# Attention scores in one 64-row product, and each key tile's values in two halves

## The edit

The second stack goes. One stack now holds 62 rows of products (six groups of eight, then one more pairing of eight rows and one cut to six, `LOW`) and, in rows 62 and 63, the two rows of the maximum, for which the keys are filled with -1. So the scores of a half are two products of 64 rows, and the maxima use the first 62 rows. The six rows that are left in the last group hold six of a head's eight channels; the remaining small products aren't computed. The values of a key tile are issued in two halves of 256 columns: the first half after the second half of scores of the next key tile, the second half after the first scores of the tile behind that. The first and the last key tile of a head are issued whole. The whole of the key stacks is now filled ahead of the loads, the stack of the first head before those of the others.

```diff
-MAIN = 2 * PAIRED + 2 * HD
-EXT = 64
+SIDE = 64
+LOW = HD - SHIFT
+MAIN = SIDE - SHIFT
...
-        q_stack = attn_sb("q_stack", [128, UN, 2, HALF], BF16)
+        q_stack = attn_sb("q_stack", [128, UN, HALF], BF16)
...
-        k_ext = [attn_sb("k_ext", [128, 2, L], BF16)[:],
-                 ln_xc[:].bitcast(BF16).rearrange("p (u t) -> p u t", u=2)]
...
-                for a in range(3):
-                    times = 3 if a < 2 else 2
+                for a in range(2):
                     at = lo + a * PAIRED
-                    eng.dma_start(stack[at:at + times * HD], k_dram[rows, a, 0:keys].unsqueeze(1).to_broadcast([HD, times, keys])).then_inc(stack_in[u], 16)
-                eng.dma_start(ext[lo + SHIFT:lo + SHIFT + HD], k_dram[rows, 2, 0:L]).then_inc(stack_in[u], 16)
+                    eng.dma_start(stack[at:at + PAIRED], k_dram[first:first + HD, a, 0:keys].unsqueeze(1).to_broadcast([HD, 3, keys])).then_inc(stack_in[u], 16)
+                at = lo + 2 * PAIRED
+                eng.dma_start(stack[at:at + HD], k_dram[first:first + HD, 2, 0:keys]).then_inc(stack_in[u], 16)
+                eng.dma_start(stack[at + HD:lo + MAIN], k_dram[first:first + LOW, 2, 0:keys]).then_inc(stack_in[u], 16)
...
-                def scores(u, kt, hf, slot, part, side):
-                    k = (k_stack[:, u, :], k_ext[u // 2][:, u % 2, :])[part]
-                    at = hf * C
-                    return mm(psum[:, 2 * slot + side, :], k[side_rows(side), kt * 128:(kt + 1) * 128],
-                              q_stack[side_rows(side), u, part, at:at + C], start=part == 0, stop=part == 1)
-
-                def values(h, u, kt, rows):
+                def scores(u, kt, hf, slot, side):
+                    rows = side_rows(side, SIDE)
+                    return mm(psum[:, 2 * slot + side, :], k_stack[rows, u, kt * 128:(kt + 1) * 128],
+                              q_stack[rows, u, hf * C:(hf + 1) * C], start=True, stop=True)
+
+                def values(h, u, kt, rows, part=None):
                     if kt == 0:
                         pe.wait_ge(v_head_ready, h + 1)
                         pe.wait_ge(o_copied, h + 1)
                     pe.wait_ge(p_ready, h * ENTRIES + (entry(kt, 1, rows) + 5))
+                    lo, hi = (0, C) if part is None else (part * C // 2, (part + 1) * C // 2)
                     for j in range(NC):
-                        i = mm(psum[32 * j:32 * j + VM, 7, :], v_head[:, u, kt, :], probs[:, kt % 4, j * C:(j + 1) * C],
-                               start=kt == 0, stop=kt == KT - 1)
-                    i.then_inc(pv_done, 1)
+                        i = mm(psum[32 * j:32 * j + VM, 7, lo:hi], v_head[:, u, kt, :], probs[:, kt % 4, j * C + lo:j * C + hi],
+                               start=kt == 0, stop=kt == KT - 1, skip_group_check=True)
+                    if part != 0:
+                        i.then_inc(pv_done, 1)
+
+                def late_values(h, u, kt, hf, rows):
+
+                    at = 2 * kt + hf
+                    if at == 0 and h:
+                        values(h - 1, (u - 1) % UN, KT - 2, True, 1)
+                    elif at == 1 and h:
+                        values(h - 1, (u - 1) % UN, KT - 1, True)
+                    elif at == 3:
+                        values(h, u, 0, rows)
+                    elif at > 4:
+                        values(h, u, kt - 2 + hf, rows, 1 - hf)
...
-                            scores(u, kt, hf, n % 2, 0, 1)
-                            scores(u, kt, hf, n % 2, 0, 0)
-                            scores(u, kt, hf, n % 2, 1, 1)
-                            scores(u, kt, hf, n % 2, 1, 0).then_inc(s2_ps, 1)
+                            scores(u, kt, hf, n % 2, 1)
+                            scores(u, kt, hf, n % 2, 0).then_inc(s2_ps, 1)
                             lower()
-                        if kt:
-                            values(h, u, kt - 1, following)
-                        elif h:
-                            values(h - 1, (u - 1) % UN, KT - 1, True)
+                            late_values(h, u, kt, hf, following)
...
+                values(NH - 1, UN - 1, KT - 2, False, 1)
                 values(NH - 1, UN - 1, KT - 1, False)
...
-                g.memset(k_ext[0].bitcast(F32), TWO_MINUS_ONES).then_inc(stacks_clear, 1)
-                g.memset(q_stack[:, :, 1, :].bitcast(F32), 0.0).then_inc(stacks_clear, 1)
+                g.memset(k_stack[:, 0, :].bitcast(F32), TWO_MINUS_ONES).then_inc(stacks_clear, 1)
+                g.memset(q_stack[:].bitcast(F32), 0.0).then_inc(stacks_clear, 1)
                 pool.wait_ge(ln_xn_ready, 3 * NC)
-                g.memset(k_ext[1].bitcast(F32), TWO_MINUS_ONES).then_inc(stacks_clear, 1)
+                g.memset(k_stack[:, 1:UN, :].bitcast(F32), TWO_MINUS_ONES).then_inc(stacks_clear, 1)
```

More of the change, by code:

```diff
@@ L550, in half, with side_rows @@
             return t[:, hf * HALF:(hf + 1) * HALF]
-        def side_rows(side):
-            return slice(EXT * side, EXT * (side + 1))
+        def side_rows(side, count):
+            return slice(SIDE * side, SIDE * side + count)
         def load_q(eng, h, u):
-            rows, stack = bass.ds(h * HD, HD), q_stack[:, u]
+            at, stack = h * HD, q_stack[:, u]
             for side in range(2):
[L559 to L563, removed]
+                lo = SIDE * side
+                every = q_dram[at:at + HD, :, side].rearrange("i b f t -> (i b) (f t)")
+                eng.dma_start(stack[lo:lo + 2 * PAIRED, :], every.unsqueeze(0).to_broadcast([2, PAIRED, HALF])).then_inc(stack_in[u], 16)
+                eng.dma_start(stack[lo + 2 * PAIRED:lo + 2 * PAIRED + HD, :], q_dram[at:at + HD, 0, side].rearrange("i f t -> i (f t)")).then_inc(stack_in[u], 16)
+                eng.dma_start(stack[lo + 2 * PAIRED + HD:lo + MAIN, :], q_dram[at:at + LOW, 1, side].rearrange("i f t -> i (f t)")).then_inc(stack_in[u], 16)
@@ L565, in load_k @@
         def load_k(eng, h, u):
             keys = L + C if h else L
-            rows, stack, ext = bass.ds(h * HD, HD), k_stack[:, u, 0:keys], k_ext[u // 2][:, u % 2, :]
+            first, stack = h * HD, k_stack[:, u, 0:keys]
             for side in range(2):
-                lo = EXT * side
-                for a in range(3):
-                    times = 3 if a < 2 else 2
+                lo = SIDE * side
+                for a in range(2):
                     at = lo + a * PAIRED
-                    eng.dma_start(stack[at:at + times * HD], k_dram[rows, a, 0:keys].unsqueeze(1).to_broadcast([HD, times, keys])).then_inc(stack_in[u], 16)
-                eng.dma_start(ext[lo + SHIFT:lo + SHIFT + HD], k_dram[rows, 2, 0:L]).then_inc(stack_in[u], 16)
+                    eng.dma_start(stack[at:at + PAIRED], k_dram[first:first + HD, a, 0:keys].unsqueeze(1).to_broadcast([HD, 3, keys])).then_inc(stack_in[u], 16)
+                at = lo + 2 * PAIRED
+                eng.dma_start(stack[at:at + HD], k_dram[first:first + HD, 2, 0:keys]).then_inc(stack_in[u], 16)
+                eng.dma_start(stack[at + HD:lo + MAIN], k_dram[first:first + LOW, 2, 0:keys]).then_inc(stack_in[u], 16)
@@ L580, in load_rows @@
                 rows = shift_rows[side * SHIFT * TPC:(side + 1) * SHIFT * TPC, hf, :]
-                eng.dma_start(q_stack[EXT * side:EXT * side + SHIFT, u, 1, hf * C:(hf + 1) * C], rows).then_inc(rows_in[hf], 16)
+                eng.dma_start(q_stack[SIDE * side + MAIN:SIDE * (side + 1), u, hf * C:(hf + 1) * C], rows).then_inc(rows_in[hf], 16)
         def store_q(eng, hf):
@@ L593, in first_q @@
             for side in sides:
-                lo = EXT * side
+                lo = SIDE * side
                 every = q_dram[0:HD, :, side, hf].rearrange("i b t -> (i b) t")
-                eng.dma_start(q_stack[lo:lo + 2 * PAIRED, 0, 0, cols], every.unsqueeze(0).to_broadcast([2, PAIRED, C])).then_inc(first_q_in[hf], 16)
-                eng.dma_start(q_stack[lo + 2 * PAIRED:lo + MAIN, 0, 0, cols], q_dram[0:HD, 0:2, side, hf].rearrange("i b t -> i b t")).then_inc(first_q_in[hf], 16)
-                eng.dma_start(q_stack[lo + SHIFT:lo + SHIFT + HD, 0, 1, cols], q_dram[0:HD, 2, side, hf]).then_inc(first_q_in[hf], 16)
+                eng.dma_start(q_stack[lo:lo + 2 * PAIRED, 0, cols], every.unsqueeze(0).to_broadcast([2, PAIRED, C])).then_inc(first_q_in[hf], 16)
+                eng.dma_start(q_stack[lo + 2 * PAIRED:lo + 2 * PAIRED + HD, 0, cols], q_dram[0:HD, 0, side, hf]).then_inc(first_q_in[hf], 16)
+                eng.dma_start(q_stack[lo + 2 * PAIRED + HD:lo + MAIN, 0, cols], q_dram[0:LOW, 1, side, hf]).then_inc(first_q_in[hf], 16)
         def store_chunks(eng, h, chunks):
@@ L655, in attention @@
                 sp.wait_ge(k_stored, 32)
-                sp.wait_ge(stacks_clear, 3)
+                sp.wait_ge(stacks_clear, 2)
                 load_k(sp, 0, 0)
@@ L666, in attention @@
                 sp.wait_ge(k_stored, 48)
+                sp.wait_ge(stacks_clear, 3)
                 load_q(sp, 1, 1)
```

(6 more changed lines are left out.)

## The computation

```python
q = apply_rope(split_heads(x @ Wq.T + bq), cos, sin)   # 16 heads of 8 channels
k = apply_rope(split_heads(x @ Wk.T + bk), cos, sin)
v = split_heads(x @ Wv.T + bv)
attn = softmax(q @ k.T / sqrt(8))                      # 2048 x 2048 in each head
out = merge_heads(attn @ v) @ Wo.T + bo
```

## Baseline

| | before |
|---|---|
| median of three runs | 1191.19 us |
| profiled execution, its own time | 1191.25 us |
| span of its profile | 1189.4 us |
| TensorE matmul busy | 1065.5 us, 90% |
| VectorE busy | 858.5 us, 72% |
| ScalarE busy | 803.5 us, 68% |
| GpSimd busy | 291.2 us, 24% |
| mean granted TensorE clock | 0.954 |

### Its profile

One profiled execution on the slowest core, in us unless ns is written; L12 is line 12 of the kernel. 1 busy time (PEld: TensorE's weight loads), 2 busy tenths in 40 slices (PEclk: granted clock), 3 DMA queues, 4 the chain that ended last, 5 costly groups with the idle time before them and its releaser, 6 DMA issues.

```text
span 1189.4 us, 20670 instructions
## 1 busy us (share of the span) xinstructions
PE 1065.5 (90%) x7532; PEld 501.1 (42%) x7532; DVE 858.5 (72%) x1585; ACT 803.5 (68%) x1206; POOL 291.2 (24%) x296
## 2 busy tenths in 40 slices
PE   9847677898886799999999999999999999988985
PEld 6412224898753233333333333333333332147985
DVE  2599998376256888888888888888888886064223
ACT  3653432585555688888888888888888888931222
POOL 0079871676253200000000000000000000005772
PEclk8969998898897899999999999999999999988998
DMA  3055621797324301100110011001100100017984
GB/s 104 1 182 184 192 104 49 259 289 243 116 99 143 100 1 39 38 27 13 38 38 23 16 38 38 17 22 38 38 10 29 34 4 2 4 39 251 287 262 155
DMA packets 49896, 106.09 MB, mean 89 GB/s; under 512 B 9572, under 2 KB 12036, under 8 KB 49412
## 3 DMA queue, kind: packets, MB, share of 16 engines
q1 hardware_dynamic: 44166, 93.78, 24.4%
q0 software_dynamic: 4544, 9.32, 2.6%
q10 hardware_dynamic: 1086, 1.68, 0.4%
HBM read 91.38 MB, written 12.94 MB: 88 GB/s over the span
## 4 chain that ended last, share of the span: by engine, by line
PE 62%; issue 11%; ACT 8%; DVE 8%; DMA 6%; POOL 5%; SPq 1%; ACTq 0%; DVEq 0%; POOLq 0%
PE psum L965 18%; PE psum L956 16%; PE psum L944 11%; ACT probs L1329 5%; PE psum L1075 4%; PE psum L1086 4%; DMA x_got<-xtok_dram,get_row 3%; POOL y_dram L1560 2%; DVE ssm_h L1754 2%; POOL x_got L1552 1%; PE psum L788 1%; PE psum L1058 1%; DMA y_in<-y_dram 1%; PE psum L768 1%; POOL h0T L1473 1%
## 5 line engine op out<-in xcount | busy, mean ns | idle before, releaser
L1329 ACT ACTIVATE probs<-psum 128x1024 f32<-128x1024 f32 x512 | 496.4, 1024 | 52.4 <-PE psum L956 52.2
L2034 DVE TENSOR_REDUCE tile_max<-psum 128x1 f32<-128x512 f32 x720 | 466.7, 686 | 68.9 <-PE psum L944 63.4
L944 PE MATMUL psum<-k_stack,q_stack 64*128 64x512 bf16 x994 | 332.7, 386 | 11.3 <-DMA q_stack<-q_dram 8.3
L956 PE MATMUL psum<-q_stack,k_stack 64*128 64x512 bf16 x1024 | 284.8, 381 | 5.1 <-DMA q_stack<-shift_rows 1.4
L965 PE MATMUL psum<-probs,v_head 128*32 128x512 f32 x2048 | 272.8, 605 | 0.6 <-ACT probs L1329 0.6
L944 PEld LDWEIGHTS psum<-k_stack,q_stack 64*128 64x128 bf16 x994 | 89.7, 94 | 267.1 <-DVE tile_max L2034 120.7
L1525 POOL TENSOR_TENSOR max_parts<-row_max,no_shift 128x8 bf16<-128x8 f32 x32 | 6.4, 200 | 591.8 <-DVE row_max L2010 591.8
L956 PE MATMUL psum<-q_stack,k_ext 64*128 64x512 bf16 x512 | 144.4, 379 | 0.0
L956 PE MATMUL psum<-q_stack,ln_xc 64*128 64x512 bf16 x512 | 137.6, 376 | 0.0
L956 PEld LDWEIGHTS psum<-q_stack,k_stack 64*128 64x128 bf16 x1024 | 70.2, 93 | 54.2 <-ACT probs L1329 31.8
L1075 PE MATMUL psum<-x_cols,w1r 128*128 128x128 f32 (+1 forms) x624 | 88.6, 288 | 2.4 <-DMA w1r<-w 1.8
(11 more groups left out here) (291 smaller groups left out, 1225.9 us busy)
## 6 DMA issues: line engine op xcount, KB each, us to landing
w1r<-w SPq DMA_DIRECT2D x78, 256.0 KB, 4.1
w2r<-w SPq DMA_DIRECT2D x78, 256.0 KB, 4.2
ssm_b<-bc_dram SPq DMA_DIRECT2D x32, 512.0 KB, 4.3
k_stack<-k_dram SPq DMA_DIRECT2D x60, 120.0 KB
y_in<-y_dram SPq DMA_DIRECT2D x16, 256.0 KB, 4.8
q_stack<-q_dram SPq DMA_DIRECT2D x30, 96.0 KB
bc_p<-bc_dram SPq DMA_DIRECT2D x5, 512.0 KB, 5.6
k_stack<-k_dram SPq DMA_DIRECT2D x30, 80.0 KB
```

The costliest lines, as they stand in the source:

```text
L944: mm(bank, queries, k_stack[rows, u, keys:keys + C], start=True, stop=True).then_inc(s1_ps, 1)
L956: return mm(psum[:, 2 * slot + side, :], k[side_rows(side), kt * 128:(kt + 1) * 128], q_stack[side_rows(side), u, part, at:at + C], start= ...
L1329: f(probs[:, kt % 4, hf * HALF:(hf + 1) * HALF], banks(2 * slot, 2), ACT.Exp, scale=SCALE).then_inc(p_ready, 1)
L2034: v.tensor_reduce(top, bank, AX.X, ALU.max).then_inc(s1_read, 1)
```

## On the chip

The edit saved 3.3% of the run time.

| | before | after |
|---|---|---|
| median | 1188.04 us (10 runs) | 1150.44 us (10 runs) |
| range | 1186.72 to 1197.57 us | 1146.32 to 1159.06 us |
| profiled execution | 1191.25 us | 1148.43 us |
| span of its profile | 1189.4 us | 1146.6 us |
| mean granted clock | 0.954 | 0.950 |

The ratio after to before is 0.9674, with a 95% interval of 0.9642 to 0.9707: about 38 us faster.

What follows compares the result with a forecast made beforehand. TensorE was taken to set the pace: 2.50 - 0.43 + 0.14 = 2.21 us per key tile, taken as 2.37 us for engines waiting in order. Over 240 key tiles, 0.13 us each gave 31 us: 1161 us, range 1145 to 1184 us.

Steps and rivals of the forecast that it cites:

- TensorE alone sets the pace before: Attention heads before the change: TensorE busy all but 1.2 of 170 us, ScalarE and VectorE mostly waiting for it; 2.50 us per key tile.
- A pair of products costs 0.215 us, two of them 0.43 us per key tile: Scores in the heads: a 64-row pair takes about 0.215 us; dropping one per half saves 0.43 us per key tile.
- The split pays the start of a block twice, 0.14 us: Values of a key tile: two halves add no columns but a second block start, estimated at 0.14 us.
- TensorE's forecast of 2.21 us: TensorE's part of a key tile after the change: 2.50 - 0.43 + 0.14 = 2.21 us, level with ScalarE and VectorE.
- The split as a cost and nothing else: Values in two halves: counted only as an added block start, 0.14 us per key tile, with no gain from their placing.
- the prediction's sum: TensorE's time per key tile in the heads: 2.50 less 0.43 for the dropped pair, plus 0.14 for the split.
- Three engines at 2.2 us that wait for each other don't meet their floor; 2.37 us: Key tile after the change: TensorE, ScalarE and VectorE wait for each other in order, so 2.37 us was taken.
- the 0.16 us above the floor: Key tile after the change: the allowance between TensorE's 2.21 us and the 2.37 us taken, for engines waiting in order.
- 240 key tiles, 31 us, and 1 or 2 us in the last head: Fifteen heads with maxima: 240 x 0.13 = 31 us gained; the last head, paced by ScalarE, gains 1 or 2 us.
- The longer fill of the key stacks: Start of the attention: extra fill time, covered by the last head's 1 or 2 us left as slack.
- The clock as the way to the other side: Attention: gaps on TensorE lower the granted clock; a fifth at half clock gives about 1265 us; slower by over 0.5%, chance 0.10.
- The example that the prediction gave: Last head before the change: same column load without maxima, full 2.4 GHz kept (granted 1.00) although scores waited for ScalarE.

## Afterwards

### Why the prediction was right, and where it missed

The main cause is two changes that need each other. One pair of 64-row score products less per half takes work off TensorE, the engine of matrix products; the values in two halves at two places spread the maxima tiles (score tiles made ahead for the next head's row maxima), so that the three PSUM banks in which they wait to be read don't hold TensorE up. Neither does it alone. With the pair dropped and the values left whole, the kernel took 1176.7 us (ratio 0.989); with the values split and both pairs kept, 1241.6 us (1.046); with both changes, 1150.4 us (0.967).

- **TensorE alone sets the pace before.** Half right. Adding TensorE work, by the split with both pairs kept, cost 54 us, the mean key tile rising from 2.50 to 2.70 us. But taking work off it, by dropping one pair with the values left whole, gained some 13 us and nothing in a regular key tile: two of them took 4.88 us, as before. The time went into waits for the banks of the maxima: their weight loads waited 246 us for VectorE from 430 to 960 us, before 183 us. They were close to the limit before: the weight load of a key tile's fourth maxima tile waited 0.20 us for VectorE there, too (at 760.79 us of its trace).
- **A pair of products costs 0.215 us, two of them 0.43 us per key tile.** Right as a price: the scores of a half take 0.22 us in the chain of the changed kernel, 0.43 us before.
- **The split pays the start of a block twice, 0.14 us.** Right in the term, 2 x 0.57 us against 1.00 us, but the split has a second price, about 0.11 us per key tile: maxima tiles that ran side by side are now parted by values. TensorE's forecast of 2.21 us was met at 2.22 us only for a regular tile. It had been reckoned from the mean of 2.50 us, where TensorE's own regular tile took 2.39 us, and the two slips of 0.11 us cancelled. That was luck.
- **The split as a cost and nothing else.** This is the step that failed. By the prediction's sum, dropping the pair with the values left whole would have been the better kernel. It measured 26 us slower than the change. Four maxima tiles then fall between two blocks of values; the fourth waits for one of three banks, and the 1.00 us block waits behind it. With VectorE's plain reductions cut to half the keys (685 to 420 ns) the kernel with whole values took 1148.8 us, and the split on top of that 1144.4 us: with the banks read sooner, the place of the values is worth 4 us instead of 26. So the hold on the banks is the main reason. It isn't all of it: two regular key tiles took 4.61 us with whole values and short reductions, 4.44 us in the change. With the two halves issued together at the old place the kernel took 1176.8 us, so the smaller products are not the reason.
- **Three engines at 2.2 us that wait for each other don't meet their floor; 2.37 us.** The number is near, 2.345 us from 430 to 960 us, but the reason failed, and the 0.16 us above the floor had been worked out from no row. Regular key tiles do meet it, with 2.22 us. The rest lies in two steps beside them: 28 times a row of maxima is handed over (two key tiles in 5.15 instead of 4.44 us), and 14 times the head changes (5.10 us). That makes 28 x 0.71 + 14 x 0.66 = 29 us (estimate from the trace of the change), and 226 x (2.345 - 2.22) = 28 us are to be explained.
- **What limits the kernel after.** ScalarE and VectorE are busy 499 and 497 of 530 us. Leaving out half of the values of 14 of 16 key tiles, 0.57 us of TensorE's 2.22 us per key tile, gave 1145.6 us, no gain that can be measured; shorter reductions gave 1144.4 us, some 9 us by the ratios. So relief of TensorE or of VectorE alone brings little. TensorE reads 518 of 530 us busy all the same. The Trainium skill, "Trainium Kernel Development and Optimization", section "Performance Expectations", calls matmul busy time a bad metric for the distance to the limit, as matmuls are pipelined. The trace agrees: with a quarter of the work of most key tiles gone, TensorE still read 480.9 of 530 us busy, and the time hardly moved.
- **240 key tiles, 31 us, and 1 or 2 us in the last head.** The fifteen heads gave 35.3 us in the profiled pair, the last head 3.7 us. A further 3.1 us come from the stages ahead, which the prediction left out. The longer fill of the key stacks was small as assumed: its last part took 3.30 us on GpSimd where the fill there took 1.80 us.
- **The clock as the way to the other side.** It didn't come: the granted clock was 1.00 from 430 to 960 us in the changed kernel, and also with half of the values left out, where TensorE was busy 480.9 of 530 us. The example that the prediction gave, the last head of the kernel before, said little on gaps: its row has TensorE busy 9.86 of 10 us.

What stays open: whether ScalarE alone now sets the time, as no run relieved it; and why a change of heads costs more than before, of which the shorter reductions take off a part (5.10 to 4.84 us, against 4.44 and 4.43 us for regular tiles).

### What to carry to other kernels

When one in-order engine feeds two others through few buffers, look at the order of its work as well as at the sum: a long block in one place can take back what a shorter list of work gave. A split that only costs by the sum can be worth it for what it lets flow between its parts, and here it was worth it only once the engine had slack: it cost 54 us before the slack was there and brought 26 us after. That more work on an engine costs time doesn't show that less work gains time: a second limit may lie level with the first, as the banks did here. To tell a held-up consumer from buffers that are held too long, shorten what holds the buffer and leave the order alone, and then compare the regular steps and not only the mean.

### What the runs showed that was not expected

- The steps that hand over a row's maximum got dearer. Two key tiles with such a step take 5.15 us after, from 762.94 to 768.09, against 4.43 us without (768.09 to 772.52). Before it was 967.89 - 962.60 = 5.29 us against 4.88 us. With one stack and the values left whole the step cost next to nothing, 4.91 against 4.88 us, so it is with the split that it got dearer. The row's product takes one of the two pairs of banks for scores; the scores behind it wait 0.27 us for the exponential ahead, and ScalarE for the scores, 0.38 and 0.29 us:

```profile
764.75 0.25 ACT L1323 ACTIVATE shift_rows<-psum 16x128 bf16<-16x128 f32 x1
...
764.94 0.39 PE L956 MATMUL psum<-q_stack,k_stack 64*128 64x512 bf16 x2 [0.27 <-ACT probs L1339]
...
765.37 1.02 ACT L1339 ACTIVATE probs<-psum 128x1024 f32<-128x1024 f32 x1 [0.38 <-PE psum L956]
...
766.69 1.02 ACT L1339 ACTIVATE probs<-psum 128x1024 f32<-128x1024 f32 x1 [0.29 <-PE psum L956]
```

- Exponentials that never wait start closer together than their rows are long. In the last head after the change 30 of them take 27.60 us; with 1.02 us for the last that is (27.60 - 1.02) / 29 = 0.92 us from start to start:

```profile
971.11 27.60 ACT L1339 ACTIVATE probs<-psum 128x1024 f32<-128x1024 f32 x30
```
